# A sandwich of two transformer layers on eight cores: a ternary MLP in one pass over half-size tiles, and attention norms taken at the start of a block

## The chip, the cores and the metric

The kernel runs as one launch on the 8 cores of a Trainium2 chip. The batch of 16 samples (T = 2048 tokens, D = 1024) is split, two samples a core, and the cores do not exchange data. The metric is the device time of the slowest core in microseconds (us). Matrix products take bf16 operands and sum in fp32.

## The reference

Two sandwich layers stand one behind the other, each with an attention part and an MLP part; every part is normalised before and after and added to x. The change touches the MLP of the first layer and the attention of the second:

```python
    def _L0_ffn_ref(x, W_fc, ln_w, ln_b, W_proj):
...
            gamma = jnp.mean(jnp.abs(W)) + EPS
            Ws = W / gamma
            Wq = jnp.sign(Ws) * jnp.minimum(jnp.round(jnp.abs(Ws)), 1.0)
...
        h = jnp.einsum('btd,hd->bth', x, absmean(W_fc))
        h = jax.nn.gelu(h, approximate=False)
        h = layernorm(h, ln_w, ln_b)
        return jnp.einsum('bth,dh->btd', h, absmean(W_proj))

    def _L1_attn_ref(x_BSE, w_q, w_k, w_v, w_o):
...
        logits_BSHM = jnp.einsum('BSHK,BMHK->BSHM', q_BSHK, k_BMHK) / math.sqrt(Kq)
...
        probs_BSHM = jax.nn.softmax(logits_BSHM + mask, axis=3)
        out_BSHK = jnp.einsum('BSHM,BMHK->BSHK', probs_BSHM, v_BMHK)
        return jnp.einsum('BSHK,EHK->BSE', out_BSHK, w_o)
...
    x = x + _layernorm(_L0_attn_ref(_layernorm(x, axis=-1), ...
    x = x + _layernorm(_L0_ffn_ref(_layernorm(x, axis=-1), ...
    x = x + _layernorm(_L1_attn_ref(_layernorm(x, axis=-1), ...
    x = x + _layernorm(_L1_ffn_ref(_layernorm(x, axis=-1), ...
```

W_fc takes 1024 values to 4096 hidden ones and W_proj takes them back; both are made ternary (-1, 0, 1) on the chip. The attention is causal, with 16 heads of 64. The last part is a linear layer with routed low-rank additions.

## The kernel before

A small planner class (`Prog`) takes every operation with the buffers that it reads and writes, keeps one strict program order for each engine, and puts a semaphore wait wherever an operation depends on another engine. A dependency is on a whole buffer; one PSUM bank is one buffer. A second class (`Arena`) hands out SBUF addresses; two tensors at the same address wait for each other. So the order in which the code calls its stages is the order of work on each engine. Activations are kept transposed, D on the partitions and tokens on the free axis.

There are four phases, one after the other. Phase 1 (L242 to 629) is the first layer, in tiles of 256 tokens. Phase 2 (L651 to 960) is the MLP. Phase 3 (L964 to 1131) makes q, k and v. Phase 4 (L1135 to 1583) is the attention and the routed layer.

**Phase 2** works on tiles of `TT` = 512 tokens, eight a core, in two passes. First `quant` (L758 to 807) makes the ternary W_fc and keeps it in SBUF. Then comes the fc pass. `stA2` (L811) loads a tile of x (L816), casts it on ACT (L820), squares it on POOL (L822), calls `emit_ln_stats` and applies the norm on DVE (L825, L828). `stF2` (L832) has 256 matmuls (L836) in 32 groups of eight, each with a Gelu on ACT (L842) into the hidden buffer `hb`. `stH2` (L846) squares the hidden tensor on POOL (L849) into `h2b`, takes the statistics and normalises four groups on DVE: subtraction (L854), multiplication (L859) and eight `tensor_scalar` for scale and shift (L864), in place in `hb`. POOL stores the result to DRAM as `hl` (L870). The tensor `s1`, which the subtractions write, shares its address with `h2b`. `quant` then makes the ternary W_proj at the place of W_fc, and the projection pass follows: `stL2` loads `hl` (L905) and copies x to the output tensor within DRAM (L910), `stP2` has 256 matmuls a tile (L920) with copies on ACT (L926), and `stO2` takes the norm (L933 to L941) and adds the result to the output in DRAM with an accumulating DMA (L945).

`emit_ln_stats` (L684) is a chain: sums of the values in bank 4 (L689) and of the squares in bank 5 (L695) on PE; five small DVE operations on one partition (L700 to L712); Sqrt on ACT (L715); reciprocal on DVE (L718); two fp32 matmuls on PE that spread mean and reciprocal over the partitions (L721, L724); two copies out of PSUM on ACT (L727, L729). Phase 1 has the same chain (its last sums L354, its apply L409).

**Phase 4** goes over 2 samples and 4 query blocks `qb` of 512 tokens. A block scores against 4(qb + 1) blocks of 128 keys. For each of 16 heads `kload` (L1339) brings k into one of three buffers. `stH` (L1347) makes row 64 of q, a bound on the scores that keeps Exp in range: Square of q on ACT (L1375), a sum on PE (L1378), Sqrt on ACT (L1382), a multiplication by minus the largest norm of k on DVE (L1386). In block 0 it first finds that largest norm, with four rounds of Square on ACT (L1354), sum on PE (L1358) and maximum on DVE (L1362), then Sqrt (L1368). `stB_st` has the score matmuls (L1396), Exp (L1403) and the causal mask on POOL (L1407); `stB_pv` the products with v (L1417); `stB_fin` brings the softmax sum of the head before to a bf16 row on DVE (L1430), spreads it on PE (L1432), and makes its reciprocal as Ln (L1436), negation (L1440) and Exp (L1443) before the last multiplication (L1446). The head loop calls them so:

```
            kload(0)
            kload(1)
            stH(0)
            for h in range(H):
                if h + 2 < H:
                    kload(h + 2)
...
                if h + 1 < H:
                    stH(h + 1)
                stB_st(h, 0, nh)
                stB_pv(h, 0, nh)
```

Behind the heads a block has the output projection (L1471), two layer norms with copies out of PSUM on DVE (L1301, L1303; apply L1309, L1314), the routed layer, the residual (L1577) and the store (L1580).

Of the kernel before, what the change touches and what calls it, by code (L numbers as in the profile page):

```python
# [650 lines left out]
def emit_phase2(nc, P, A, dram, pb):  # L651
    TT = 512
# [30 lines left out]

    def emit_ln_stats(src_t, srcB, sq_t, sqB_, nchunks, tag):  # L684
        srcBl = srcB if isinstance(srcB, list) else [srcB]
        for c in range(nchunks):
            rb_ = srcBl[min(c * len(srcBl) // nchunks, len(srcBl) - 1)]
            P.op("tensor",
                 lambda e, c=c: e.matmul(pb[4][0][0:1, 0:TT], onesc[:, 0:1],  # L689
                                         ap3(src_t, c * TT, [[nchunks * TT, 128], [1, TT]]),  # L690
                                         start=(c == 0), stop=(c == nchunks - 1)),
                 reads=[rb_, onescB], writes=[pb[4][1]], tag=f"{tag}_sum")
        for c in range(nchunks):
            P.op("tensor",
                 lambda e, c=c: e.matmul(pb[5][0][0:1, 0:TT], onesc[:, 0:1],  # L695
                                         ap3(sq_t, c * TT, [[nchunks * TT, 128], [1, TT]]),
                                         start=(c == 0), stop=(c == nchunks - 1)),
                 reads=[sqB_, onescB], writes=[pb[5][1]], tag=f"{tag}_ssq")
        n = nchunks * 128
        P.op("vector", lambda e, n=n: e.tensor_scalar_mul(out=stat[0:1, 0:TT],  # L700
                                                          in0=pb[4][0][0:1, 0:TT], scalar1=1.0 / n),
             reads=[pb[4][1]], writes=[statB], tag=f"{tag}_mu")
        P.op("vector", lambda e, n=n: e.tensor_scalar_mul(out=stat[0:1, TT:2 * TT],
                                                          in0=pb[5][0][0:1, 0:TT], scalar1=1.0 / n),
             reads=[pb[5][1]], writes=[statB], tag=f"{tag}_ex2")
        P.op("vector", lambda e: e.tensor_mul(out=stat[0:1, 2 * TT:3 * TT],
                                              in0=stat[0:1, 0:TT], in1=stat[0:1, 0:TT]),
             reads=[statB], writes=[statB], tag=f"{tag}_musq")
        P.op("vector", lambda e: e.tensor_sub(out=stat[0:1, TT:2 * TT],
                                              in0=stat[0:1, TT:2 * TT], in1=stat[0:1, 2 * TT:3 * TT]),  # L710
             reads=[statB], writes=[statB], tag=f"{tag}_var")
        P.op("vector", lambda e: e.tensor_scalar_add(out=stat[0:1, TT:2 * TT],  # L712
                                                     in0=stat[0:1, TT:2 * TT], scalar1=LN_EPS),
             reads=[statB], writes=[statB], tag=f"{tag}_vee")
        P.op("scalar", lambda e: e.activation(out=stat[0:1, TT:2 * TT],  # L715
                                              in_=stat[0:1, TT:2 * TT], func=AF.Sqrt),
             reads=[statB], writes=[statB], tag=f"{tag}_sd")
        P.op("vector", lambda e: e.reciprocal(out=stat[0:1, 2 * TT:3 * TT],  # L718
                                              in_=stat[0:1, TT:2 * TT]),
             reads=[statB], writes=[statB], tag=f"{tag}_rstd")  # L720
        P.op("tensor", lambda e: e.matmul(pb[4][0][:, 0:TT], onesr[0:1, :],  # L721
                                          stat[0:1, 0:TT], start=True, stop=True),
             reads=[statB, onesrB], writes=[pb[4][1]], tag=f"{tag}_bmu")
        P.op("tensor", lambda e: e.matmul(pb[5][0][:, 0:TT], onesr[0:1, :],  # L724
                                          stat[0:1, 2 * TT:3 * TT], start=True, stop=True),
             reads=[statB, onesrB], writes=[pb[5][1]], tag=f"{tag}_brs")
        P.op("scalar", lambda e: e.copy(out=muB[:, :], in_=pb[4][0][:, 0:TT]),  # L727
             reads=[pb[4][1]], writes=[muBB], tag=f"{tag}_emu")
        P.op("scalar", lambda e: e.copy(out=rstdB[:, :], in_=pb[5][0][:, 0:TT]),  # L729
             reads=[pb[5][1]], writes=[rstdBB], tag=f"{tag}_ers")  # L730
# [223 lines left out]
    for ti in range(NT):  # L954
        stO2(ti)
        if ti + 1 < NT:
            stP2(ti + 1)
# [754 lines left out]
```

How the kernel before makes its waits and increments, by code:

```python
        def replay(ename, eng):  # L175
            for (o, needs_drain, ww) in streams[ename]:
                if needs_drain:
                    eng.drain()
                for key, val in ww:
                    eng.wait_ge(sems[key], val)
                ins = o.emit(eng)
                if o.kind == "dma":
                    ins.then_inc(sems[("dma", o.skey)], 16)
                elif o.inc_needed:
                    ins.then_inc(sems[("eng", o.eng)], 1)
            finals = {}
            for o in dma_by_queue[ename]:
                finals[o.skey] = skey_cnt[o.skey]
            for sk, v in finals.items():
                eng.wait_ge(sems[("dma", sk)], v)
```

## Time and profile before

| | us |
|---|---|
| two runs, median | 9991.33 |
| the two runs | 9957.4 and 10025.26 |
| the profiled execution, time | 9958.13 |
| its span on the slowest core (core 2) | 9956.6 |
| spans of the eight cores | 9937.1 to 9956.6 |
| PE busy | 4513.4 (45%) |
| DVE busy | 3367.5 (34%) |
| ACT busy | 2702.1 (27%) |
| POOL busy | 1473.3 (15%) |
| phase 1, phase 2, phase 3, phase 4 | 2699, 2850, 598, 3810 |

The engines are PE (matrix), DVE (vector), ACT (activations, tables), POOL and SP (the latter issues loads). Busy shares are means over a span of very different stages. The phases' times are read off the timeline by the first instructions of each. Every core does the same work, so one core stands for all.

### The profile page before, as it was taken

Reading aid. Unit: us, or ns where it says so; the run is one execution under the profiler, and the core shown is the slowest. Engines: PE = TensorE matmul, PEld = TensorE weight load, DVE = VectorE, ACT = ScalarE, POOL = GpSimd, SP = SyncE. Lnnn points to the kernel's source line nnn. Section 1 sums busy time; section 2 is a strip of 40 time slices with the busy share of each in tenths; the row PEclk is TensorE's granted clock in tenths of the full one; section 3 lists DMA queues with packets and bytes.
Section 4 is the critical chain, followed back from the end, with each engine's and each line's share of the span. In section 5 each row is a group of like instructions: output and inputs, shape, how many; then the busy total and the mean of one; then the engine's idle time right before and its main releaser. Section 6 shows DMA issues by size and latency. Waiting matters only on the chain.

```text
span 9956.6 us, 54875 instructions; the slowest of 8 cores (9937.1 to 9956.6 us)
## 1 busy us (share of the span) xinstructions
PE 4513.4 (45%) x16244; PEld 1759.0 (18%) x16244; DVE 3367.5 (34%) x3102; ACT 2702.1 (27%) x3861; POOL 1473.3 (15%) x836
## 2 busy tenths in 40 slices
...
GB/s 59 26 13 26 16 23 17 21 17 13 43 93 26 33 26 30 32 19 61 137 102 76 93 72 90 13 29 14 29 10 28 28 28 11 32 27 14 26 12 10
DMA packets 178382, 366.81 MB, mean 37 GB/s; under 512 B 9072, under 2 KB 82800, under 8 KB 176048
## 3 DMA queue, kind: packets, MB, share of 16 engines
...
q14 instruction: 145, 1.19, 0.0%
...
## 4 chain that ended last, share of the span: by engine, by line
PE 37%; DVE 25%; ACT 14%; issue 7%; POOL 6%; DMA 6%; ACTq 2%; DVEq 2%; POOLq 1%; SPq 0%
PE pb L1417 5%; PE pb L920 5%; PE pb L452 4%; PE pb L836 4%; PE pb L1396 4%; ACT p_ptb L1403 3%; POOL p_h2b L849 2%; ACTq L178 1%; DVE p_s L854 1%; DVE p_s L859 1%; DVE p_hb L864 1%; DMA x<-p_s 1%; DVEq L178 1%; PE pb L1471 1%; PE pb L1552 1%
## 5 line engine op out<-in xcount | busy, mean ns | idle before, releaser
L1396 PE MATMUL pb<-p_qa,p_khw 65*128 65x512 bf16 x1280 | 640.6, 558 | 659.0 <-ACT p_ptb L1403 466.5
L1403 ACT ACTIVATE p_ptb<-pb 128x512 bf16<-128x512 f32 x1280 | 697.9, 594 | 337.8 <-PE pb L1396 299.2
L836 PE MATMUL pb<-p_xln,p_wfq 128*128 128x512 bf16 x2048 | 480.8, 400 | 487.7 <-ACT p_hb L842 478.8
L1407 POOL TENSOR_SCALAR_AFFINE_SELECT p_ptb<-p_ptb 128x512 bf16<-128x512 bf16 x512 | 302.0, 612 | 2153.7 <-ACT p_ptb L1403 2149.8
L452 PE MATMUL pb<-p_xk,p_wk 128*128 128x256 bf16 x1024 | 196.8, 357 | 870.7 <-ACT p_k L463 836.6
L1417 PE MATMUL pb<-p_ptb,p_vse 128*65 128x512 bf16 x1280 | 564.9, 590 | 28.4 <-POOL p_ptb L1407 28.2
L920 PE MATMUL pb<-p2b_hl,p_wpq 128*128 128x512 bf16 x2048 | 461.1, 389 | 166.8 <-DMA p2b_hl<-hl 166.8
L1440 DVE TENSOR_SCALAR p_rbc<-p_rbc 64x512 f32<-64x512 f32 x128 | 53.6, 419 | 1375.2 <-ACT p_rbc L1436 1375.2
L700 DVE TENSOR_SCALAR p_stat<-pb 1x512 f32<-1x512 f32 x24 | 16.3, 679 | 1137.3 <-PE pb L689 1137.3
L836 PEld LDWEIGHTS pb<-p_xln,p_wfq 128*128 128x128 bf16 x2048 | 208.1, 102 | 768.6 <-issue 551.3
L1396 PEld LDWEIGHTS pb<-p_qa,p_khw 65*128 65x128 bf16 x1280 | 124.7, 106 | 1171.9 <-issue 1167.0
L589 PE MATMUL pb<-p_rw,p_wo 128*128 128x256 bf16 x1024 | 183.1, 339 | 227.7 <-ACT p_xb L595 131.7
L452 PEld LDWEIGHTS pb<-p_xk,p_wk 128*128 128x128 bf16 x1024 | 115.8, 122 | 957.8 <-issue 923.4
L920 PEld LDWEIGHTS pb<-p2b_hl,p_wpq 128*128 128x128 bf16 x2048 | 204.0, 100 | 430.5 <-issue 201.0
L1417 PEld LDWEIGHTS pb<-p_ptb,p_vse 128*65 128x65 bf16 x1280 | 206.0, 161 | 324.3 <-issue 316.0
L849 POOL TENSOR_TENSOR p_h2b<-p_hb 128x16384 bf16<-128x16384 bf16 x8 | 219.9, 27491 | 240.2 <-PE pb L689 216.4
L842 ACT ACTIVATE p_hb<-pb 128x512 bf16<-128x512 f32 x256 | 152.9, 597 | 293.0 <-PE pb L836 291.5
L565 DVE TENSOR_SCALAR p_s<-p_s 128x2048 f32<-128x2048 f32 x16 | 21.3, 1332 | 589.2 <-ACT p_s L563 589.2
L1378 PE MATMUL pb<-p_qsqb,p_ones 64*1 64x512 bf16 x128 | 70.2, 548 | 311.8 <-ACT p_qsqb L1375 311.8
L1403 ACT ACT_TABLE_LOAD x120 | 154.0, 1283 | 184.6 <-PE pb L1396 182.5
L1580 POOL DMA_DIRECT2D out<-p_x2t x8 | 7.3, 907 | 1329.5 <-DVE p_qa L1386 998.2
L1386 DVE TENSOR_SCALAR p_qa<-p_qa,p_mks 1x512 bf16<-1x512 bf16 x128 | 44.1, 345 | 456.9 <-ACT p_qa L1382 456.5
...
## 6 DMA issues: line engine op xcount, KB each, us to landing
...
p_khw<-kh SPq DMA_DIRECT2D x128, 256.0 KB, 3.5
p_xin<-x SPq DMA_DIRECT2D x16, 1024.0 KB, 5.4
x<-p_xin POOLq DMA_DIRECT2D x16, 1024.0 KB, 5.1
x<-p_s POOLq DMA_DIRECT2D x16, 1024.0 KB, 9.3
...
```

Source lines behind the costliest of these rows:

```text
L178: eng.drain()
L452: e.matmul(pb[bank][0][:, 0:TT], wt[:, ec * 1024 + dc * 128: ec * 1024 + dc * 128 + 128], src_t[:, ec * TT:(ec + 1) * TT], start=(ec == 0) ...
L589: P.op("tensor", lambda e, cc=cc, dc=dc, bank=bank, rw_=rw_: e.matmul(pb[bank][0][:, 0:TT], wob[:, dc * 1024 + cc * 128: dc * 1024 + cc * ...
L836: P.op("tensor", lambda e, hc=hc, ec=ec, bank=bank: e.matmul(pb[bank][0][:, 0:TT], wfq[:, ec * HFF + hc * 128: ec * HFF + hc * 128 + 128], ...
L842: P.op("scalar", lambda e, hc=hc, bank=bank: e.activation(out=hb[:, hc * TT:(hc + 1) * TT], in_=pb[bank][0][:, 0:TT], func=AF.Gelu), reads ...
L849: P.op("gpsimd", lambda e: e.tensor_mul(out=h2b[:, :], in0=hb[:, :], in1=hb[:, :]), reads=list(hbG), writes=[h2bB], tag=f"p2hsq{ti}")
L854: P.op("vector", lambda e, off=off: e.tensor_tensor(out=v3(s1, EC), in0=ap3(hb, off, [[HC * TT, 128], [TT, 8], [1, TT]]), in1=b3(muB, EC), ...
L920: P.op("tensor", lambda e, dc=dc, hc=hc, bank=bank, hl_=hl_: e.matmul(pb[bank][0][:, 0:TT], wpq[:, hc * D + dc * 128: hc * D + dc * 128 + ...
L1396: P.op("tensor", lambda e, h=h, km=km, kb=kb, bank=bank: e.matmul(pb[bank][0][:, 0:QB], kb[0:65, km * 128: km * 128 + 128], qa[0:65, h * Q ...
L1403: P.op("scalar", lambda e, pt=pt, bank=bank: e.activation(out=pt[:, :], in_=pb[bank][0][:, 0:QB], func=AF.Exp), reads=[pb[bank][1]], write ...
L1407: P.op("gpsimd", lambda e, pt=pt, km=km, qb=qb: e.affine_select(out=pt[:, :], in_=pt[:, :], pattern=[[1, QB]], compare_op=ALU.is_ge, fill=0.0,
L1417: P.op("tensor", lambda e, h=h, km=km, pt=pt, nk=nk128, ob=ob: e.matmul(ob[0][0:65, 0:QB], vse[:, (km * H + h) * 65: (km * H + h) * 65 + 6 ...
```

## The change

In phase 2 the tile is halved to `TT` = 256 (16 tiles), and the two passes become one. Both ternary weights stay in SBUF, 128 KB a partition together, and both are made before the first tile. A new stage `stC2` follows `stH2`: it projects straight from `hb` (banks 2 and 3), casts on DVE, takes the norm, adds the residual to the loaded x tile on DVE and stores that tile. The hidden tensor's way through DRAM, the copy of x within DRAM and the accumulating DMA are gone. In `emit_ln_stats` both sums stand in bank 4 and both broadcasts in bank 5. The cast of x goes from ACT to DVE. `h2b` now shares its address with the projection's output `xout`, no longer with `s1`.

In phase 4 `stH` is split. `knorm` finds the largest squared norm of k; in block 0 it runs for all 16 heads ahead of the head loop, with its own loads of k, and heads 0 and 1 are loaded again. `stHq` makes row 64 for four heads at once at a block's start, with one Square, four sums, one Sqrt of the product and one negation. The head loop has no norm left. The two copies of the layer norm's broadcasts go from DVE to ACT, and so does the cast of the softmax row.

```diff
-    TT = 512
+    TT = 256
...
     quant(wfc_h, wfc_b, EC, HFF, wfq, wfqB, "f")
+    quant(wpr_h, wpr_b, HC, D, wpq, wpqB, "p")
...
-        P.op("scalar", lambda e, xt=xt: e.copy(out=xb[:, :], in_=xt[:, :]),
+        P.op("vector", lambda e, xt=xt: e.tensor_copy(out=xb[:, :], in_=xt[:, :]),
...
-        P.dma("gpsimd", lambda e, d=dst: e.dma_start(
-                out=d, in_=ap3(hb, 0, [[HC * TT, 128], [TT, HC], [1, TT]])),
-              reads=list(hbG), writes=[hl_subs[ti]], tag=f"p2hst{ti}")
+    def stC2(ti):
...
+                P.op("tensor", lambda e, dc=dc, hc=hc, bank=bank: e.matmul(
+                        pb[bank][0][:, 0:TT],
+                        wpq[:, hc * D + dc * 128: hc * D + dc * 128 + 128],
+                        hb[:, hc * TT:(hc + 1) * TT],
...
+        P.op("vector", lambda e, xt=xt: e.tensor_add(out=xt[:, :], in0=xt[:, :], in1=s1[:, :]),
...
     for ti in range(NT):
         stH2(ti)
+        stC2(ti)
         if ti + 1 < NT:
             stF2(ti + 1)
         if ti + 2 < NT:
             stA2(ti + 2)
...
-            def stH(h):
+            def knorm(h):
...
+            def stHq(h4):
+                qs, qsB = qsq4
+                P.op("scalar", lambda e, h4=h4, qs=qs: e.activation(
+                        out=qs[:, :], in_=qa[0:64, h4 * QB: (h4 + 4) * QB], func=AF.Square),
...
+                for h in range(h4, h4 + 4):
...
+                    P.op("vector", lambda e, h=h, bank=bank: e.tensor_scalar_mul(
+                            out=qa[64:65, h * QB: h * QB + QB],
+                            in0=pb[bank][0][0:1, 0:QB],
+                            scalar1=mks[0:1, s * H + h: s * H + h + 1]),
...
-                        return e.tensor_copy(out=sr_[0:1, 0:QB], in_=ob[0][64:65, 0:QB])
-                P.op("vector", _cast, reads=[ob[1]], writes=[srB_], tag=f"{blk}_rs{h}")
+                        return e.copy(out=sr_[0:1, 0:QB], in_=ob[0][64:65, 0:QB])
+                P.op("scalar", _cast, reads=[ob[1]], writes=[srB_], tag=f"{blk}_rs{h}")
...
-            stH(0)
+            if qb == 0:
+                for h in range(H):
+                    if h + 2 < H:
+                        kload(h + 2)
+                    knorm(h)
+                kload(0)
+                kload(1)
+            for h4 in range(0, H, 4):
+                stHq(h4)
...
-                if h + 1 < H:
-                    stH(h + 1)
```

The order on PE in phase 2, one tile before: the fc (L836), the sums of the next x (L689, L695), its broadcasts (L721, L724), the hidden sums and their broadcasts, the next fc.

```order
L689 MATMUL pb<-p_xb,p_onesc 1x512 x8
L695 MATMUL pb<-p_sqx,p_onesc 1x512 x8
L721 MATMUL pb<-p_stat,p_onesr 128x512
L724 MATMUL pb<-p_stat,p_onesr 128x512
L689 MATMUL pb<-p_hb,p_onesc 1x512 x32
L695 MATMUL pb<-p_h2b,p_onesc 1x512 x32
L721 MATMUL pb<-p_stat,p_onesr 128x512
L724 MATMUL pb<-p_stat,p_onesr 128x512
L836 MATMUL pb<-p_xln,p_wfq 128x512 x256
```

The same place in the changed kernel (sums L763 and L769, broadcasts L795 and L798, projection L875):

```order
L763 MATMUL pb<-p_hb,p_onesc 1x256 x32
L769 MATMUL pb<-p_h2b,p_onesc 1x256 x32
L795 MATMUL pb<-p_stat,p_onesr 128x256
L798 MATMUL pb<-p_stat,p_onesr 128x256
L875 MATMUL pb<-p_hb,p_wpq 128x256 x256
L763 MATMUL pb<-p_xb,p_onesc 1x256 x8
L769 MATMUL pb<-p_sqx,p_onesc 1x256 x8
L795 MATMUL pb<-p_stat,p_onesr 128x256
L798 MATMUL pb<-p_stat,p_onesr 128x256
L836 MATMUL pb<-p_xln,p_wfq 128x256 x256
```

Between the hidden sums and the next fc now stand the projection of the same tile and a third chain of sums and broadcasts, with half as many columns in each matmul; the projection of before stood in a pass of its own, later.

The order on ACT in block 0 of phase 4, one head of before, from the Ln of one head to that of the next (`p_khw`: k; `p_mkrow`: its norms; `p_ptb`: probabilities; `p_rbc`: reciprocals):

```order
L1436 ACTIVATE p_rbc_175<-pb 64x512
L1443 ACTIVATE p_rbc_175<-p_rbc_175 64x512
L1354 ACTIVATE p_ksqb<-p_khw_149 64x512 x4
L1368 ACTIVATE p_mkrow_182<-p_mkrow_182 1x1
L1375 ACTIVATE p_qsqb<-p_qa 64x512
L1382 ACTIVATE p_qa<-pb 1x512
L1403 ACTIVATE p_ptb_154<-pb 128x512
L1403 ACTIVATE p_ptb_155<-pb 128x512
L1403 ACTIVATE p_ptb_156<-pb 128x512
L1403 ACTIVATE p_ptb_157<-pb 128x512
L1436 ACTIVATE p_rbc_176<-pb 64x512
```

The same in the changed kernel (Exp L1361, cast L1388, Ln L1394, Exp of the reciprocal L1401):

```order
L1394 ACTIVATE p_rbc_165<-pb 64x512
L1401 ACTIVATE p_rbc_165<-p_rbc_165 64x512
L1361 ACTIVATE p_ptb_144<-pb 128x512
L1361 ACTIVATE p_ptb_145<-pb 128x512
L1361 ACTIVATE p_ptb_146<-pb 128x512
L1361 ACTIVATE p_ptb_147<-pb 128x512
L1388 CAST p_srow_168<-pb 1x512
L1394 ACTIVATE p_rbc_166<-pb 64x512
L1401 ACTIVATE p_rbc_166<-p_rbc_166 64x512
```

The four squares of k, the Square of q and both Sqrt have left the head; the cast of the softmax row has come in behind the Exps and ahead of Ln. At the start of every block, behind the k norms in block 0, ACT has gained four pairs of a Square of 2048 elements (L1321) and a Sqrt of 2048 (L1337) ahead of the first Exp.

## Rows read from the trace of the kernel before

**Rows 1.** windows by stage, core 2: busy PE, PEld, DVE, ACT, POOL; PEclk; DMA share; GB/s
```profile
2699.00:2900.00 201.00, 28.59 (x66) 7.48 (x66) 55.05 (x18) 89.52 (x26) 5.15 (x9) 0.53 0.47 122
2900.00:4581.00 1681.00, 738.01 (x2752) 288.26 (x2752) 597.33 (x432) 227.70 (x328) 289.67 (x24) 0.69 0.08 27
4581.00:4846.00 265.00, 32.90 (x66) 4.12 (x66) 64.14 (x66) 101.47 (x97) 17.07 (x33) 0.50 0.42 107
4846.00:5549.00 703.00, 546.38 (x2210) 227.56 (x2211) 125.14 (x68) 81.47 (x97) 69.91 (x17) 0.85 0.41 99
...
6654.00:7062.00 408.00, 206.92 (x510) 60.95 (x510) 117.17 (x137) 168.19 (x248) 38.64 (x65) 0.60 0.08 23
```

**Rows 2.** timeline, one fc-pass tile: start, us, engine, line, operation, out<-in, count [idle before]
```profile
3342.27 1.73 POOL L870 DMA_DIRECT2D hl<-p_hb  x1 [76.52 <-DVE p_hb L864]
...
3360.00 54.63 PE L836 MATMUL pb<-p_xln,p_wfq 128*128 128x512 bf16 x240 [68.34 <-ACT p_hb L842]
...
3450.19 27.49 POOL L849 TENSOR_TENSOR p_h2b<-p_hb 128x16384 bf16<-128x16384 bf16 x1 [24.15 <-PE pb L689]
```

**Rows 3.** timeline of DVE in the same tile, a part of one hidden group
```profile
3501.39 4.42 DVE L859 TENSOR_TENSOR p_s<-p_s,p_rstdB 128x4096 f32<-128x4096 f32 x1 [0.16 <-issue]
3505.91 5.04 DVE L864 TENSOR_SCALAR p_hb<-p_s,p_lnw,p_lnb 128x512 bf16<-128x512 f32 x8
```

**Rows 4.** windows, the fc of that tile after its first 8 us
```profile
3368.00:3415.00 47.00, 46.63 (x217) 20.95 (x214) 0.00 (x0) 16.40 (x28) 0.00 (x0) 1.00 0.00 1
```

**Rows 5.** timeline of phase 1, 256 tokens a tile
```profile
1371.77 1.03 PE L452 MATMUL pb<-p_xv,p_wv 128*128 128x256 bf16 x8 [0.61 <-ACT p_v L463]
...
1409.78 1.86 PE L354 MATMUL pb<-p_sqx,p_onesc 128*1 128x256 bf16 x8 [12.37 <-POOL p_sqx L405]
...
1419.12 2.29 DVE L409 TENSOR_TENSOR p_s<-p_xin,p_muB 128x2048 f32<-128x2048 f32 x1 [1.97 <-ACT p_muB L386]
```

**Rows 6.** DMA issues: count, KB each, median us from issue to landing
```profile
p_khw<-kh SPq DMA_DIRECT2D x128, 256.0 KB, 3.5
p_xin<-x SPq DMA_DIRECT2D x16, 1024.0 KB, 5.4
```

**Rows 7.** timeline of the attention, qb 1, heads with the next head's norm
```profile
6758.80 0.40 PE L1432 MATMUL pb<-p_srow,p_onesrb 1*64 1x512 bf16 x1
...
6761.04 0.61 ACT L1375 ACTIVATE p_qsqb<-p_qa 64x512 bf16<-64x512 bf16 x1
...
6764.36 1.28 ACT L1403 ACT_TABLE_LOAD   x1
...
6765.65 1.08 ACT L1403 ACTIVATE p_ptb<-pb 128x512 bf16<-128x512 f32 x2
...
6773.72 0.63 PE L1432 MATMUL pb<-p_srow,p_onesrb 1*64 1x512 bf16 x1
```

**Rows 8.** timeline, the last heads of the same block
```profile
6877.62 0.44 PE L1432 MATMUL pb<-p_srow,p_onesrb 1*64 1x512 bf16 x1
...
6888.12 0.40 PE L1432 MATMUL pb<-p_srow,p_onesrb 1*64 1x512 bf16 x1
```

**Rows 9.** timeline, qb 0, one head's norms up to its first Exp
```profile
6402.84 0.61 ACT L1354 ACTIVATE p_ksqb<-p_khw 64x512 bf16<-64x512 bf16 x1
...
6407.39 0.63 ACT L1354 ACTIVATE p_ksqb<-p_khw 64x512 bf16<-64x512 bf16 x1 [0.93 <-PE pb L1358]
...
6414.69 1.09 ACT L1403 ACTIVATE p_ptb<-pb 128x512 bf16<-128x512 f32 x2
```

**Rows 10.** timeline, the end of block qb 1 and the start of qb 2
```profile
7036.08 0.69 DVE L1301 COPY p_muB<-pb 128x512 f32<-128x512 f32 x1 [2.29 <-PE pb L1295]
...
7038.57 2.29 DVE L1309 TENSOR_TENSOR p_s<-p_fout,p_muB 128x2048 f32<-128x2048 f32 x1
...
7048.42 4.43 DVE L1577 TENSOR_TENSOR p_x2t<-p_x2t,p_fout 128x4096 f32<-128x4096 f32 x1
...
7072.84 1.08 ACT L1403 ACTIVATE p_ptb<-pb 128x512 bf16<-128x512 f32 x2
```

More of the change, by code:

```diff
@@ L675, in emit_phase2 @@
     rstdB, rstdBB = A.alloc("p2_rstdB", 128, TT, F32)
-    P.op("vector", lambda e: e.memset(onesr[:, :], 1.0), writes=[onesrB], tag="p2ones_r")
-    P.op("vector", lambda e: e.memset(onesc[:, :], 1.0), writes=[onescB], tag="p2ones_c")
-    P.dma("sync", lambda e: e.dma_start(out=lnw[:, :], in_=lnw_h.ap()),
-          reads=[lnw_b], writes=[lnwB], tag="lnw_ld")
-    P.dma("sync", lambda e: e.dma_start(out=lnb[:, :], in_=lnb_h.ap()),
-          reads=[lnb_b], writes=[lnbB], tag="lnb_ld")
[L684 to L730, printed above, removed]
@@ L811, in stA2, with b3, v3 @@
+    def b3(t, nch, off=0):
+        return ap3(t, off, [[TT, 128], [0, nch], [1, TT]])
+    def v3(t, nch, off=0):
+        return ap3(t, off, [[nch * TT, 128], [TT, nch], [1, TT]])
     def stA2(ti):
@@ L915, in stP2 @@
-    def stP2(ti):
-        hl_, hlB_ = hlin[ti % 2]
-        for dc in range(EC):
-            bank = 2 + dc % 2
-            for hc in range(HC):
-                P.op("tensor", lambda e, dc=dc, hc=hc, bank=bank, hl_=hl_: e.matmul(
-                        pb[bank][0][:, 0:TT],
-                        wpq[:, hc * D + dc * 128: hc * D + dc * 128 + 128],
-                        hl_[:, hc * TT:(hc + 1) * TT],
-                        start=(hc == 0), stop=(hc == HC - 1)),
-                     reads=[wpqB, hlB_], writes=[pb[bank][1]], tag=f"p2pj{ti}_{dc}_{hc}")
-            P.op("scalar", lambda e, dc=dc, bank=bank: e.copy(
-                    out=xout[:, dc * TT:(dc + 1) * TT], in_=pb[bank][0][:, 0:TT]),
-                 reads=[pb[bank][1]], writes=[xoutB], tag=f"p2pe{ti}_{dc}")
@@ L951, in emit_phase2 @@
-    stL2(0)
-    stP2(0)
-    stL2(1)
[L954 to L957, printed above, removed]
-        if ti + 2 < NT:
-            stL2(ti + 2)
     A.reset(base)
```

243 lines of the change are left out of this document (131 added, 112 removed).

## The prediction

> **What bounds the kernel now.** I read the windows of the stages first. In none of them is an engine busy throughout: in the fc pass of phase 2 (1681 us) PE works 738 us, DVE 597 and POOL 290; in a block of the attention (408 us) PE works 207, ACT 168 and DVE 117 [rows 1]. So chains bound it, work handed from engine to engine, and a change is worth what it takes out of a chain. The two weight stages (201 and 265 us) and the projection pass (703 us, PE busy 546) complete phase 2: 2850 us.
>
> Then the timeline of one 512-token tile of the fc pass; eight tiles make the pass, some 210 us each. The fc takes 54.6 us. POOL later squares the hidden tensor (27.5 us), DVE normalises it in four groups, POOL stores it, and only then may Gelu write the hidden buffer again: from the store's issue at 3342.27 to the next fc's start at 3360.00 pass 17.7 us [rows 2]. One group on DVE is a subtraction and a multiplication of 4.4 us and eight scale-and-shift instructions (5.0 us), 14.2 with the gaps [rows 3]. Of PE's clock the rows show 2.4 GHz in the fc (granted share 1.00; 217 matmuls of 512 columns in 46.6 us, 0.215 each) [rows 4] and a mean of 0.69 over the pass [rows 1].
>
> In the attention I read the timeline of heads. With the next head's norm in the loop, the reciprocal broadcasts L1432 of two heads lie 14.92 us apart; between them ACT goes through Square, a wait for PE, a table load, Sqrt and a second table load, 4.61 us from Square's start to the first Exp [rows 7]. The last heads of a block have no norm left to do, and there the same two instructions are 10.50 us apart [rows 8].
>
> **Phase 2, a tile of 256 tokens.** I lay one cycle out along PE, from the end of an fc.
> - Sums of the next tile's x and the chain to its broadcast. In phase 1, whose tiles have 256 tokens, the apply on DVE starts 7.5 us after the last sum's end (1409.78 + 1.86 to 1419.12) [rows 5], a table load of 1.28 included. With two times eight matmuls ahead (1.9 us at 2.4 GHz, two times 0.86) and the second broadcast behind, PE is free again at about 10.1.
> - 64 hidden sums. Eight 256-column matmuls took 1.86 us at 1.2 GHz and 1.03 at 2.4, to the end of the last [rows 5]; so 7 to 15 us, of which I take 9.6: 19.7. POOL's square is halved to 13.8, beside these, done at 14.4: hidden, and uncovered if it took over 5 us longer.
> - Chain to DVE, 7.5: 27.3.
> - Four DVE groups. Subtraction and multiplication took 2.29 us at half the size [rows 5]. A 256-wide scale-and-shift is in no row: 0.63 (the 512-wide pitch [rows 3]) and 0.315 (half) bound it, and I take 0.49. A group is 2.38 + 2.38 + 8 x 0.49 = 8.65 us, four are 34.6: 61.9. The matmuls of the first output chunk follow group by group beneath.
> - 232 projection matmuls after the last group: 0.108 each (half of 0.215), 25.0, and about 2.6 for a slow start (the fc of before lost 54.6 - 240 x 0.215 = 3.0): 89.5.
> - Copy 0.5, the cast now on DVE 1.3, POOL's square 3.6, sums 1.9, chain to the end of both broadcasts 7.0: 103.9. All of it lies on PE's path, since the next fc is queued behind these sums and broadcasts. Subtraction, multiplication, residual and store follow beside that fc.
> - The fc, 256 x 0.108 + 2.7 = 30.3: a cycle of 134.2.
>
> Before, 256 tokens cost (1681 + 703)/16 = 149.0 [rows 1]. The halved tile alone would lose, as every chain is paid twice as often, but the hidden store and reload, the DRAM copy and the second pass's own waits go, and 14.8 us a tile are left. Beside the cycles stand the weights (466, less some 20 for a first load that no longer waits at a pass's start; 0 to 40), a first tile of 24.5 (load 5.4, cast 1.3, square 3.6, sums 2, chain 7.5, apply 4.7), its fc and a tail of 9.5: 446 + 24.5 + 30.3 + 16 x 103.9 + 15 x 30.3 + 9.5 = 2627. **Phase 2: -223.**
>
> DMA: the x of the tile after next goes into a buffer that the last store must have left. That store and load, 1 MB each (5.4 us for a load [rows 6]), start after the residual add, 7 us into the fc, and with cast and square end some 7 us before the fc does: none of it counts.
>
> Bounds: the scale-and-shift moves the sum by 512 x (-0.175 to +0.14) = -90 to +72 us, the hidden sums by 16 x (-2.6 to +5.3) = -42 to +85.
>
> A page speaks on the table loads: the Trainium skill ("ScalarE: Activation LUTs", What ACT_TABLE_LOAD costs) gives 1283 ns for a load and 1380 ns more for a drain. The trace agrees with the first and shows no drain: Exp starts 1.29 us after the load does [rows 7]. By the page each tile's load ahead of Sqrt would cost 16 x 1.38 = 22 us more in all.
>
> **Attention.** Norms leave the loop for the block's start; four heads share one Square, one Sqrt and one negation.
> - Blocks qb 1 to 3: 14 heads have a norm inside the loop (head 0's and 1's already stand ahead of the first scores). 14.92 - 10.50 = 4.42 us each, 61.9 a block. At the start each group of four heads is Square of 2048 elements (between 0.61, one head's [rows 7], and 2.44; I take 1.9), a sum on PE 0.6, four multiplications from PSUM (0.69 for a copy of that shape [rows 10]), Sqrt 1.9 and 0.6 of handing over: 7.75; the first group's Square and handing over lie beside earlier work, so 28.3 for the four, and a table load. Today the first Exp comes at 7072.84, 20.0 us after the residual add of the block before ends (7048.42 + 4.43) [rows 10], a time set by the store, the load of x2t and that of k. 28.3 + 1.3 reaches over it by 9.6. Net 52.3, six blocks: -314.
> - Block qb 0: a head's k-norm and q-norm take from 6402.84 to 6414.69, 11.85 us [rows 9]; 14 of them are 166. Hoisted, the 16 k-norms still run one after the other, four squares each of 1.52 us (6402.84 to 6407.39 is three) [rows 9]: 98, with the loads of k (3.5 us [rows 6], three buffers) beneath. 98 + 28.3 + 1.3, less the 20 of the present start with its two heads, is 108, and with 4 for the wait at the second load of heads 0 and 1 it is 112. Net 54, two blocks: -108.
> - The layer norms' copies go from DVE to ACT: the subtraction at 7038.57 could have started when the first copy ended, 7036.77 [rows 10], as DVE no longer waits in line for the second. 1.75 each, 24 of them: -42.
> - The row cast goes from DVE to ACT, behind the next head's Exps and ahead of Ln. There ACT waits for the broadcast anyway, which on PE stands behind that head's projections. Cost 0; if it came onto the chain, 0.6 x 128 = 77.
>
> **Attention: -464.** Sum: -223 - 464 = -687 from the profiled execution's 9958. That is 33 below the median of the two runs (9991) and agrees with the faster of them (9957), so I forecast **9270**.
>
> **The rivals.**
> - *A: PE stays at 1.2 GHz in the halved tile*, its 256-column bursts being shorter between pauses. Then the fc costs 256 x 0.215 = 55, 25 more than forecast; the projection 232 x 0.108 = 25 less the slow start counted, 22; the sums 4: 51 us a tile, 816 in all, **10,085**, slower than before. It decides from 43 us a tile, which takes five sixths of the matmuls. For it: phase 2's mean clock of 0.69, and the slow start of every burst. Against: in phase 1, groups of eight 256-column matmuls, with a pause after each, ran at 1.03 us [rows 5], and here 256 stand in a row. The Trainium skill ("TensorE: Matmul & The Clock Gate", HAM oscillation) says that a kernel whose matmuls stop for data again and again starts each burst at 1.2 GHz; the stages' means of 0.50 to 0.85 agree with it.
> - *B: the last heads aren't like the others.* If the norm lay partly beneath the loads of k and the projections, only half of 4.42 comes back: 186 less, and in qb 0 some 35 less, **9490**. For it: ACT's waits may move rather than vanish. Against: rows 8 hold a whole head with its scores and Exps.
> - *C: PE is granted 2.4 GHz in the head loop*, once the waits are gone. 207 us of PE in a block at a mean of 0.60 [rows 1] would be 124 at full clock; if a third of these 83 us lies on the chain, 28 a block, 220 in all: **9050**. For it: shorter pauses. Against: ACT still has to answer every pair of score matmuls.
> - *D: the cast on ACT delays each head*, 77: **9350**, near the forecast.
>
> **How the numbers follow.** Forecast 0.55, A 0.04, B 0.13, C 0.15, D 0.13. The bounds of phase 2 span 9140 to 9430, B and C reach 9490 and 9050; 9050 to 9480 leaves out A, half of B, a part of C and the far ends, some 0.2. A measurement of this kernel tells about 2% from no change, so faster means below 9759. Everything but A and a stack of several misses is there: faster 0.92, same 0.04, slower 0.04.
>
> **What would show it.** Right: fc starts some 134 us apart; the projection's last 232 matmuls in under 30 us; a scale-and-shift of 0.49; the broadcasts of qb 1's heads at 10.5 us; one Exp table load at a block's start instead of one a head; the first Exp 30 us behind the residual add. Wrong: groups of eight fc matmuls at 1.7 us throughout; qb 1's heads still over 13 us apart; fc waiting for x; a phase 2 over 2750 us.

## The result and the profile after

The changed kernel takes 9481.68 us (median of 11 runs, 9461.19 to 9567.71) against 9971.41 for the kernel before: a ratio of 0.9513, with a 95% interval of 0.9484 to 0.9543. It is faster by 490 us where 687 were forecast, and 2 us above the forecast range of 9050 to 9480. In the profiled run of this kernel, and in some of its variants' runs, the cores of one die were granted a lower clock than the others (here 0.649 to 0.654 against 0.661) and took longer (here about 1%), so the lines below come from cores on the other die, and variants are compared by their tile cycle where the times alone don't decide.

The windows by stage on core 5 (span 9480.0 us); the columns are those of [rows 1]:

```profile
2690.00:3163.00 473.00, 66.91 (x152) 14.34 (x152) 128.45 (x93) 189.35 (x125) 25.56 (x42) 0.51 0.43 109
3163.00:5507.00 2344.00, 1327.41 (x9901) 1034.41 (x9902) 1067.21 (x1036) 335.87 (x814) 349.09 (x63) 0.73 0.05 15
...
6573.00:6924.00 351.00, 200.82 (x510) 60.72 (x510) 110.09 (x119) 143.07 (x218) 38.78 (x65) 0.64 0.10 27
```

The first row is both weight stages and the first tile's norm, the second the sixteen tiles, the third block qb 1 of the attention. Phase 2 takes 473 + 2344 = 2817 us. It took 2850 [rows 1], so 33 are saved where 223 were forecast. The block takes 351 us instead of 408 [rows 1], as forecast. What is missing is missing in the tiles.

The timeline of one tile on the same core, from fc start to fc start, with the statistics ahead of it:

```profile
4179.90 0.41 DVE L780 TENSOR_TENSOR p_stat<-p_stat 1x256 f32<-1x256 f32 x1
...
4185.64 3.59 PE L836 MATMUL pb<-p_xln,p_wfq 128*128 128x256 bf16 x16
...
4189.43 27.30 PE L836 MATMUL pb<-p_xln,p_wfq 128*128 128x256 bf16 x240 [0.20 <-ACT p_hb L842]
...
4216.65 1.03 PE L763 MATMUL pb<-p_xb,p_onesc 128*1 128x256 bf16 x8
...
4217.35 13.84 POOL L847 TENSOR_TENSOR p_h2b<-p_hb 128x8192 bf16<-128x8192 bf16 x1 [7.69 <-ACT p_hb L842]
...
4218.67 0.41 DVE L774 TENSOR_SCALAR p_stat<-pb 1x256 f32<-1x256 f32 x1 [12.82 <-PE pb L769]
...
4219.68 11.78 DVE L780 TENSOR_TENSOR p_stat<-p_stat 1x256 f32<-1x256 f32 x1
4231.54 0.41 DVE L783 TENSOR_TENSOR p_stat<-p_stat 1x256 f32<-1x256 f32 x1
4232.02 0.28 DVE L786 TENSOR_SCALAR p_stat<-p_stat 1x256 f32<-1x256 f32 x1
...
4238.05 5.85 PE L763 MATMUL pb<-p_hb,p_onesc 128*1 128x256 bf16 x32
...
4243.73 3.66 PE L769 MATMUL pb<-p_h2b,p_onesc 128*1 128x256 bf16 x32
...
4254.99 2.29 DVE L852 TENSOR_TENSOR p_s<-p_hb,p_muB 128x2048 f32<-128x2048 bf16 x1 [2.86 <-ACT p_muB L801]
...
4259.90 3.98 DVE L862 TENSOR_SCALAR p_hb<-p_s,p_lnw,p_lnb 128x256 bf16<-128x256 f32 x8 [0.16 <-issue]
...
4290.57 27.04 PE L875 MATMUL pb<-p_hb,p_wpq 128*128 128x256 bf16 x232 [7.00 <-DVE p_hb L862]
...
4332.07 3.21 PE L836 MATMUL pb<-p_xln,p_wfq 128*128 128x256 bf16 x16
```

The cycle is 4332.07 - 4185.64 = 146.4 us, not 134.2. The last eight sums for x start at 4217.5, and DVE makes the mean and the mean square from PSUM in 0.41 us each. Then L780, which squares the 256 means on one partition and takes 0.41 us elsewhere (4179.90), takes **11.78 us**. It ends at 4231.46; POOL's square of the hidden tensor, L847, runs from 4217.35 to 4231.19. All that follows on PE waits: the hidden sums start 21.4 us after the fc's end (4216.65), where 10.1 was forecast. On every core 15 of the 48 runs of L780 take 11 to 12 us, one in each tile but the last, which has no next x.

Two neighbouring heads inside block qb 1 of the attention after the change (broadcast L1390, cast L1388, Ln L1394):

```profile
6641.19 0.63 PE L1390 MATMUL pb<-p_srow,p_onesrb 1*64 1x512 bf16 x1
...
6649.18 0.58 ACT L1388 CAST p_srow<-pb 1x512 bf16<-1x512 f32 x1
...
6651.74 0.63 PE L1390 MATMUL pb<-p_srow,p_onesrb 1*64 1x512 bf16 x1
...
6652.47 0.59 ACT L1394 ACTIVATE p_rbc<-pb 64x512 f32<-64x512 f32 x1 [2.72 <-PE pb L1390]
```

Two heads lie 10.55 us apart, where it was 14.92 with the norm [rows 7] and 10.50 without [rows 8]. The cast on ACT, at 6649.18, ends 2 us ahead of the broadcast: it stands beside the products with v on PE. The start of block qb 2:

```profile
6919.85 4.42 DVE L1541 TENSOR_TENSOR p_x2t<-p_x2t,p_fout 128x4096 f32<-128x4096 f32 x1
...
6927.39 1.91 ACT L1337 ACTIVATE p_qa<-p_qa 1x2048 bf16<-1x2048 bf16 x1 [13.73 <-DVE p_qa L1332]
...
6935.42 1.91 ACT L1337 ACTIVATE p_qa<-p_qa 1x2048 bf16<-1x2048 bf16 x1 [4.08 <-DVE p_qa L1332]
...
6953.43 1.28 ACT L1361 ACT_TABLE_LOAD   x1
...
6954.72 1.09 ACT L1361 ACTIVATE p_ptb<-pb 128x512 bf16<-128x512 f32 x2
```

A Sqrt of four heads comes every 8.0 us (forecast 7.75), one table load follows, and the first Exp starts 30.4 us after the residual's end (6919.85 + 4.42), where 29.6 was forecast; it was 20.0 [rows 10].

### The profile page after: what moved, and what is told of

Read it like the earlier page. It is cut to its first block, busy times and chain, and to the rows that moved or that the text cites. A ratio compares the mean times of both kernels' runs of the same rounds, so it can differ in the third digit from the quotient of the medians.

```text
span 9566.2 us, 66964 instructions; the slowest of 8 cores (9454.3 to 9566.2 us)
## 1 busy us (share of the span) xinstructions
PE 4659.6 (49%) x21204; PEld 2336.1 (24%) x21204; DVE 3660.5 (38%) x3470; ACT 2513.5 (26%) x3981; POOL 1466.0 (15%) x860
## 4 chain that ended last, share of the span: by engine, by line
PE 39%; DVE 29%; ACT 13%; issue 7%; DMA 4%; POOL 4%; DVEq 2%; POOLq 1%; ACTq 1%; SPq 0%
PE pb L836 5%; PE pb L875 5%; PE pb L1375 5%; PE pb L452 5%; PE pb L1354 3%; ACT p_ptb L1361 3%; DVE p_hb L862 2%; DVE p_stat L780 2%; DVEq L178 2%; DVE p_s L852 2%; DVE p_s L857 2%; DMA x<-p_s 1%; PE pb L1435 1%; PE pb L1516 1%; DVE p_s L434 1%
## 5 line engine op out<-in xcount | busy, mean ns | idle before, releaser
L875 PE MATMUL pb<-p_hb,p_wpq 128*128 128x256 bf16 x4096 | 573.8, 313 | 489.9 <-DVE p_hb L862 489.9
L1361 ACT ACTIVATE p_ptb<-pb 128x512 bf16<-128x512 f32 x1280 | 697.9, 593 | 361.5 <-PE pb L1354 316.8
L875 PEld LDWEIGHTS pb<-p_hb,p_wpq 128*128 128x128 bf16 x4096 | 448.8, 111 | 621.5 <-issue 522.6
L836 PE MATMUL pb<-p_xln,p_wfq 128*128 128x256 bf16 x4096 | 538.4, 303 | 9.1 <-DVE p_xln L828 5.5
L836 PEld LDWEIGHTS pb<-p_xln,p_wfq 128*128 128x128 bf16 x4096 | 439.0, 108 | 114.1 <-issue 27.0
L881 ACT COPY p_xout<-pb 128x256 f32<-128x256 f32 x128 | 47.7, 373 | 1011.9 <-PE pb L875 1011.9
L886 POOL TENSOR_TENSOR p_sqx<-p_xb 128x2048 bf16<-128x2048 bf16 x16 | 57.6, 3598 | 1463.0 <-DVE p_xb L884 1367.7
L842 ACT ACTIVATE p_hb<-pb 128x256 bf16<-128x256 f32 x512 | 196.9, 385 | 301.1 <-PE pb L836 297.7
L795 PE MATMUL pb<-p_stat,p_onesr 1*128 1x256 f32 x96 | 56.7, 692 | 424.7 <-DVE p_stat L792 424.7
L847 POOL TENSOR_TENSOR p_h2b<-p_hb 128x8192 bf16<-128x8192 bf16 x16 | 221.4, 13838 | 200.6 <-ACT p_hb L842 173.0
L862 DVE TENSOR_SCALAR p_hb<-p_s,p_lnw,p_lnb 128x256 bf16<-128x256 f32 x512 | 211.1, 412 | 52.1 <-issue 4.6
```

What stands on the lines that cost most here:

```text
L836: P.op("tensor", lambda e, hc=hc, ec=ec, bank=bank: e.matmul(pb[bank][0][:, 0:TT], wfq[:, ec * HFF + hc * 128: ec * HFF + hc * 128 + 128], ...
L842: P.op("scalar", lambda e, hc=hc, bank=bank: e.activation(out=hb[:, hc * TT:(hc + 1) * TT], in_=pb[bank][0][:, 0:TT], func=AF.Gelu), reads ...
L847: P.op("gpsimd", lambda e: e.tensor_mul(out=h2b[:, :], in0=hb[:, :], in1=hb[:, :]), reads=list(hbG), writes=[h2bB], tag=f"p2hsq{ti}")
L862: P.op("vector", lambda e, hc=hc, j=j: e.tensor_scalar(out=hb[:, hc * TT:(hc + 1) * TT], in0=s1[:, j * TT:(j + 1) * TT], scalar1=lnw[:, hc ...
L875: P.op("tensor", lambda e, dc=dc, hc=hc, bank=bank: e.matmul(pb[bank][0][:, 0:TT], wpq[:, hc * D + dc * 128: hc * D + dc * 128 + 128], hb[ ...
L1361: P.op("scalar", lambda e, pt=pt, bank=bank: e.activation(out=pt[:, :], in_=pb[bank][0][:, 0:QB], func=AF.Exp), reads=[pb[bank][1]], write ...
```

## The experiments

There were three theories on the missing 190 us. A tensor_tensor is a DVE instruction with two tensor inputs, a tensor_scalar one with a single tensor input. **P**: L780 has two inputs in SBUF and stands still until POOL's square, which reads SBUF and started a little earlier, has ended; every tile pays 11 us. **Q**: the instruction is held up by something else that ends at that time (a late wait, the buffer's layout). **R**: the stall lies beneath POOL's square, which the hidden sums need anyway, so that little would be won without it. The table has every run; its first two tell which part of the change fell short. The last column is the median distance from one fc's start to the next, on a core at the pace of most.

| run | us | ratio to before (95%) | fc to fc, us |
|---|---|---|---|
| phase 2 alone | 9946.02 | 0.9917 to 0.9981 | 146.5 |
| attention alone | 9505.16 | 0.9456 to 0.9533 | |
| PSUM inputs (b1) | 9421.41 | 0.9425 to 0.9471 | 143.2 |
| square in quarters (b2) | 9364.12 | 0.9344 to 0.9402 | 136.5 |
| old address (b3) | 9530.33 | 0.9538 to 0.9570 | 151.0 |
| b1 and b2 (b4) | 9296.72 | 0.9260 to 0.9338 | 133.1 |
| changed kernel again | 9582.88 | 0.9537 to 0.9624 | 146.5 |
| eps on ACT (d1) | 9268.33 | 0.9252 to 0.9307 | 133.2 |
| d1 and quarters (d2) | 9335.06 | 0.9298 to 0.9376 | 133.1 |
| d2, shift on ACT (e1) | 9347.11 | 0.9332 to 0.9409 | 136.5 |
| cast on DVE (c1) | 9579.58 | 0.9510 to 0.9605 | 146.5 |
| copies on DVE (c2) | 9490.57 | 0.9447 to 0.9517 | 146.5 |

**One part each.** The kernel before with `emit_phase2` or with `emit_phase4` of the changed kernel.

> The kernel before with the change of phase 2 alone (tiles of 256, one pass), attention as before. By the profiles of before and after, phase 2's forecast gain of 223 us lost about 12 us in each of 16 cycles: 20 to 45 us are left, 9930 to 9950, the same within the noise. If the attention's part fell short instead and phase 2 gave its 223: 9750.

> The kernel before with the change of the attention alone, phase 2 as before. By the profiles the attention gave what was forecast, 464: about 9505. If phase 2 had given its 223 and the attention the rest: 9700.

They took 9946 and 9505: the attention gave about its 464, phase 2 between 0.2 and 0.8%, and its tiles have the same cycle of 146.5 us. So the attention's sum stands and phase 2's does not.

**PSUM inputs (b1).** Square of the mean, variance and epsilon of phase 2's statistics:

```diff
...
-        P.op("vector", lambda e: e.tensor_mul(out=stat[0:1, 2 * TT:3 * TT],
-                                              in0=stat[0:1, 0:TT], in1=stat[0:1, 0:TT]),
...
-        P.op("vector", lambda e: e.tensor_sub(out=stat[0:1, 3 * TT:4 * TT],
-                                              in0=stat[0:1, TT:2 * TT], in1=stat[0:1, 2 * TT:3 * TT]),
...
+        P.op("vector", lambda e: e.tensor_tensor(out=stat[0:1, 2 * TT:3 * TT],
+                                                 in0=pb[4][0][0:1, 0:TT],
+                                                 in1=stat[0:1, 0:TT], op=ALU.mult),
...
+        P.op("vector", lambda e: e.tensor_tensor(out=stat[0:1, 3 * TT:4 * TT],
+                                                 in0=pb[4][0][0:1, TT:2 * TT],
+                                                 in1=stat[0:1, 2 * TT:3 * TT], op=ALU.subtract),
...
+                                                      in0=stat[0:1, 3 * TT:4 * TT],
+                                                      scalar1=1.0 / n, scalar2=LN_EPS,
+                                                      op0=ALU.mult, op1=ALU.add),
...
```

> The changed kernel, but in phase 2's statistics the square of the mean and the variance take one input from PSUM (the raw sums in bank 4) instead of two from SBUF; the copy of the squares' mean goes. Theory P (in the changed kernel DVE's first tensor_tensor with two SBUF inputs stands still until POOL's square of the hidden tensor, started a little earlier, ends; this puts 11 us on every tile's path): the square of the mean takes 0.4 to 0.5 us, fc starts come 135.5 us apart instead of 146.5, the time is 9481 - 16 x 11 = 9305. Rival Q (the instruction is slow there for a reason that isn't POOL, such as a late wait or the place of the statistics in the buffer): the 11 us stay with it or move to the variance, 9480. Rival R (the stall lies beneath POOL's square, which the hidden sums need anyway): the stall goes, the sums wait in its place, 9430 to 9480.

The cycle fell by 3 us only, and the time is 9421 where P had 9305. The timeline on core 3:

```profile
4204.56 13.84 POOL L848 TENSOR_TENSOR p_h2b<-p_hb 128x8192 bf16<-128x8192 bf16 x1 [6.82 <-ACT p_hb L843]
...
4206.39 0.41 DVE L777 TENSOR_TENSOR p_stat<-pb,p_stat 1x256 f32<-1x256 f32 x1
4206.89 0.41 DVE L781 TENSOR_TENSOR p_stat<-pb,p_stat 1x256 f32<-1x256 f32 x1
4207.39 11.14 DVE L785 TENSOR_SCALAR p_stat<-p_stat 1x256 f32<-1x256 f32 x1
```

With one input in PSUM both tensor_tensor take 0.41 us beside the running square. The next instruction, from SBUF to SBUF with a single input, now waits 11.14 us, until 4218.53; POOL ends at 4218.40. P as I had put it was too narrow, and Q was not yet excluded, since a stall that moves on looks like a late wait. The Trainium skill ("SBUF — State Buffer", Who interferes with whom) says more than P did: DVE and GpSimd (POOL) share one pair of SBUF ports, whichever starts first has it for its whole instruction, and the other waits; a DVE instruction with two SBUF inputs meets a GpSimd instruction that reads SBUF there, and a DVE instruction in a two-port mode, which tensor_scalar has, meets it too. The rows agree with it: L780 has two SBUF inputs, and the tensor_scalar that waited takes 0.28 us elsewhere (4232.02 above), where those of the same size from PSUM take 0.41 (4218.67). That it runs in a two-port mode is read from this difference and not shown otherwise.

**Square in quarters (b2) and the old address (b3).** In b2 `stF2` squares a quarter behind each eight Gelus, and the load, cast and square of the next x move between its second and third quarter; in b3 `s1` has the address of `h2b` and `xout` its own.

```diff
+            if hc % 8 == 7:
+                g = hc // 8
+                P.op("gpsimd", lambda e, g=g: e.tensor_mul(
...
     h2b, h2bB = A.alloc("p2_h2b", 128, HC * TT, BF16)
     A.reset(m2)
-    xout, xoutB = A.alloc("p2_xout", 128, EC * TT, F32)
+    s1, s1B = A.alloc("p2_s1", 128, EC * TT, F32)
...
```

> The changed kernel, but POOL squares the hidden tensor in four quarters, each behind its eight Gelus, so that three of them lie beside the fc; the load, cast and square of the next x stand between the second and third quarter. Theory P: the last quarter ends 3.5 to 4 us after the fc, the square of the mean waits 1 to 1.5 us instead of 11, fc starts are 136 to 137 us apart, the time is about 9320. Rival Q: the 11 us stay, 9480. Rival R: the sums no longer wait for the square either, 9300; so this run alone doesn't tell R from P, the one with PSUM inputs does.

> The changed kernel, but the squared hidden tensor shares its address with s1 again, as in the kernel before, so POOL's square can start only when DVE has applied the norm of x. Theory P: the square of the mean takes 0.4 us, the apply ends some 15 us after the fc, the square runs from 15 to 29, the hidden squares' sums end at about 33 instead of 31: cycle 148 to 149, time 9500 to 9520, the same within the noise though the stall is gone. Rival Q: the 11 us stay and the square comes behind them, cycle 158, 9670. Rival R: as P.

The timelines of b2 and of b3, core 1 of each:

```profile
4275.08 3.60 POOL L850 TENSOR_TENSOR p_h2b<-p_hb 128x2048 bf16<-128x2048 bf16 x1 [1.67 <-ACT p_hb L845]
...
4277.41 1.54 DVE L780 TENSOR_TENSOR p_stat<-p_stat 1x256 f32<-1x256 f32 x1
4279.03 0.41 DVE L783 TENSOR_TENSOR p_stat<-p_stat 1x256 f32<-1x256 f32 x1
```

```profile
4244.98 0.41 DVE L780 TENSOR_TENSOR p_stat<-p_stat 1x256 f32<-1x256 f32 x1
...
4257.51 13.84 POOL L847 TENSOR_TENSOR p_h2b<-p_hb 128x8192 bf16<-128x8192 bf16 x1 [21.82 <-DVE p_xln L828]
...
4271.69 6.26 PE L769 MATMUL pb<-p_h2b,p_onesc 128*1 128x256 bf16 x32 [13.82 <-POOL p_h2b L847]
```

In b2 the last quarter ends at 4278.68 and the square of the mean at 4278.95, after 1.54 us: the stall shrinks with POOL's work, to the end of which it sticks. The cycle is that of P (136 to 137). In b3 POOL starts only after the apply, the square of the mean takes 0.41, and PE waits 13.8 us for the square instead. That is against Q (158), and the cycle of 151 shows that the stall was one of two ways to pay for the same square. It is 2 us above P's 149, and the 32 sums of squares behind the wait took 6.26 us, where they take 3.66 in the changed kernel.

**Both (b4).** The edits of b1 and b2 together.

> The PSUM inputs and the quarters together. Theory P: nothing in the chain meets POOL's square any more; fc starts 135 us apart, time 9300, at most 20 below the better of the two alone. Rival Q: 9480. Rival R: 9300.

The cycle is 133.1 us (P had 135) and the time 9297 (9300). The quarters also show the wait the other way round. On core 4 of b4:

```profile
4290.10 3.59 POOL L851 TENSOR_TENSOR p_h2b<-p_hb 128x2048 bf16<-128x2048 bf16 x1 [4.45 <-PE pb L840]
...
4295.31 1.23 DVE L821 CAST p_xb<-p_xin 128x2048 bf16<-128x2048 f32 x1 [11.11 <-DMA p_xin<-x]
4295.36 4.64 POOL L851 TENSOR_TENSOR p_h2b<-p_hb 128x2048 bf16<-128x2048 bf16 x1 [1.67 <-ACT p_hb L846]
```

Here DVE's cast of x starts first, and the quarter that POOL starts 0.05 us later takes 4.64 us instead of 3.59. Six quarters on this core start within such a cast and take 3.89 to 4.64 us; the other 58 take 3.60.

**The changed kernel again, and eps on ACT (d1).** On top of b1:

```diff
...
-                                                      scalar1=1.0 / n, scalar2=LN_EPS,
-                                                      op0=ALU.mult, op1=ALU.add),
...
-                                              in_=stat[0:1, 3 * TT:4 * TT], func=AF.Sqrt),
+                                                   in_=stat[0:1, 3 * TT:4 * TT], func=AF.Sqrt,
+                                                   scale=1.0 / n, bias=epst[0:1, 0:1]),
```

> The changed kernel itself, for a time beside the three that follow: 9480, fc starts 146.5 us apart.

> As with the PSUM inputs, where the stall of 11 us moved to the next instruction, the scale-and-add of the variance from SBUF to SBUF; here that instruction is gone too: scale and epsilon go into Sqrt on ACT. Between the sums of x and its apply DVE then has no tensor_tensor with two SBUF inputs and no short tensor_scalar from SBUF to SBUF. Theory P: no instruction of the chain stands still, its broadcasts end 9 us after the fc instead of 20; the subtraction of the apply now waits for POOL, some 5 us, beside the hidden sums; fc starts 132 to 133 us apart, 9421 - 16 x 11 = 9245. Rival Q (DVE or the chain waits at that moment for something other than POOL's use of SBUF): the stall moves on to the reciprocal or the broadcasts, 9400. Rival R (the hidden sums take the stall's place): the squares' sums start only at 14.4 anyway, gain under 60, 9370 to 9400.

```profile
4261.65 13.84 POOL L846 TENSOR_TENSOR p_h2b<-p_hb 128x8192 bf16<-128x8192 bf16 x1 [6.79 <-ACT p_hb L841]
...
4263.98 0.41 DVE L783 TENSOR_TENSOR p_stat<-pb,p_stat 1x256 f32<-1x256 f32 x1
...
4266.38 1.74 DVE L791 RECIPROCAL p_stat<-p_stat 1x256 f32<-1x256 f32 x1 [1.98 <-ACT p_stat L787]
...
4270.87 6.77 DVE L824 TENSOR_TENSOR p_s<-p_xin,p_muB 128x2048 f32<-128x2048 f32 x1 [2.75 <-ACT p_muB L800]
...
4277.80 2.29 DVE L827 TENSOR_TENSOR p_xln<-p_s,p_rstdB 128x2048 bf16<-128x2048 f32 x1 [0.16 <-issue]
...
4289.33 2.29 DVE L856 TENSOR_TENSOR p_s<-p_s,p_rstdB 128x2048 f32<-128x2048 f32 x1 [0.16 <-issue]
```

This is core 5 of d1. The chain goes through beside POOL's whole square (4261.65 to 4275.49): tensor_tensor with a PSUM input 0.41, reciprocal 1.74. The next instruction with two SBUF inputs, the apply's subtraction, waits: 6.77 us instead of 2.29, and it ends 2.15 us after POOL does. It has time, beside the hidden sums, which start 9.3 us after the fc's end (4260.96 to 4270.23) instead of 21.4. The cycle is 133.2, where P had 132 to 133: 13.3 less than in the changed kernel, 200 us in the fifteen cycles. The time is 9268, where P had 9245. Against the changed kernel again, the times give 315 us; the spans of cores 0 to 3, at the same granted clock in both (0.662 to 0.667), are 9439 to 9462 there and 9228 to 9256 here and give 209 in the mean. Q falls, since nothing in the chain waits for anything else, and R, since the hidden sums did not take the stall's place.

**d2 and e1.** d1 with the quarters, and that with every second scale-and-shift as an Identity activation on ACT.

> Scale and epsilon in Sqrt and the square in four quarters together. Theory P: against the quarters with PSUM inputs (cycle 133.1) three times 0.4 and a rest of 0.6 go: 131.3, and 9297 - 29 = 9268; against the whole square with the same chain no more than 20 us, as there only the apply waits, which has time. Rival Q: 9400. Rival R: 9270, and 100 below the whole square.

> The one before, with every second scale-and-shift of the hidden norm on ACT instead of DVE. If the four DVE groups set the pace between the hidden sums and the last projection matmuls (35.5 us of the cycle), each group falls from 8.87 to some 6.9 and the cycle by 8: 123.5, 9268 - 126 = 9140. If PE's waits at 1.2 GHz between the groups or ACT's hand-over take it back: 9230.

d2's cycle is 133.1 on six of its eight cores, that of d1; the 1.8 us below b4 that P expected from the shorter chain don't show. Its 9335 holds cycles of up to 145 us on several cores, in which the fc and the last projection matmuls take some 5 us more each (on core 2, 35.5 and 32.7 instead of 30.2 and 27.5), so it is no better than d1 and not shown to be worse. e1 went the wrong way: 136.5 where 123.5 was forecast. Core 1 of e1:

```profile
4307.31 0.60 ACT L872 ACTIVATE p_hb<-p_s,p_lnb,p_lnw 128x256 bf16<-128x256 f32 x1 [5.25 <-DVE p_hb L877]
4308.01 0.41 DVE L877 TENSOR_SCALAR p_hb<-p_s,p_lnw,p_lnb 128x256 bf16<-128x256 f32 x1 [0.80 <-ACT p_hb L872]
4308.52 0.60 ACT L872 ACTIVATE p_hb<-p_s,p_lnb,p_lnw 128x256 bf16<-128x256 f32 x1 [0.61 <-DVE p_hb L877]
```

ACT and DVE take turns: each instruction starts after the other's, because the planner sees both write the same group's buffer. So e1 doesn't tell what the DVE groups are worth; that stays open.

**The two moves to ACT in the attention (c1, c2).**

```diff
...
-                P.op("scalar", _cast, reads=[ob[1]], writes=[srB_], tag=f"{blk}_rs{h}")
+                P.op("vector", _cast, reads=[ob[1]], writes=[srB_], tag=f"{blk}_rs{h}")
...
-        P.op("scalar", lambda e: e.copy(out=muB[:, :], in_=pb[6][0][:, 0:QB]),
+        P.op("vector", lambda e: e.tensor_copy(out=muB[:, :], in_=pb[6][0][:, 0:QB]),
...
```

> The changed kernel with the cast of the softmax row back on DVE. Forecast: the cast on ACT costs nothing, as ACT waits there anyway: 9481, within 15. Rival D: the cast on ACT lies on the head's chain, 0.6 x 128 = 77 less without it, 9405.

> The changed kernel with the attention's two layer-norm copies back on DVE. Forecast: 24 x 1.75 = 42 more, 9523, a ratio to the kernel before that is 0.004 higher. If the copies were beside other work: 9481.

The times alone don't tell these apart from the changed kernel. The residual adds do (L1577 before, L1541 after; count, durations in ns, first and last start): of the kernel before on core 2, of the changed kernel on core 5, of c1 on core 0 and of c2 on core 5:

```profile
L1577 DVE TENSOR_TENSOR p_x2t<-p_x2t,p_fout x8: 4425/4426/4426, 6640.6 to 9942.6; 128x4096 f32<-128x4096 f32 x8
```

```profile
L1541 DVE TENSOR_TENSOR p_x2t<-p_x2t,p_fout x8: 4424/4424/4426, 6568.4 to 9466.1; 128x4096 f32<-128x4096 f32 x8
```

```profile
L1541 DVE TENSOR_TENSOR p_x2t<-p_x2t,p_fout x8: 4425/4425/4426, 6539.0 to 9450.6; 128x4096 f32<-128x4096 f32 x8
```

```profile
L1541 DVE TENSOR_TENSOR p_x2t<-p_x2t,p_fout x8: 4424/4426/4426, 6554.2 to 9473.5; 128x4096 f32<-128x4096 f32 x8
```

Seven blocks take 3302.0 us before, then 2897.7, 2911.6 and 2919.3. Over all eight cores the changed kernel again has 2897 to 2907, c1 2912 to 2918 and c2 2918 to 2925. Without the cast on ACT the blocks are 14 us longer and not 77 shorter, so rival D falls. But the 14 are no price per head: in c1 the blocks qb 1 are 1 to 4 us shorter than in the changed kernel and the blocks qb 2 longer, and cores of the changed kernel's first run reach 2911 too. The copies on ACT save 22, some 25 in eight blocks, where I had put 42 (24 norms: a block has three with these copies, where the section on the kernel before speaks of two).

## Why the prediction was right and wrong

- **The weights and the first tile**: 473 us, forecast 446 + 24.5. Right.
- **"Sums of the next tile's x and the chain to its broadcast ... PE is free again at about 10.1"** is the step that failed: it was 21.4. The bullet after it held the error: POOL's square "beside these, done at 14.4: hidden, and uncovered if it took over 5 us longer". I asked only whether the hidden sums would wait for POOL's result. They don't; but DVE, in the middle of the x chain, waited for POOL itself, a wait that the sum put at nothing. It happens in the fifteen tiles that have a next x: 15 x 11.3 = 170 of the 190 that phase 2 fell short. Another 15 are the rest of the cycle (146.4 - 134.2 - 11.3 = 0.9 a tile). Phase 2's 2817 us are also over the 2750 that the prediction named as a sign of being wrong. What let the square start so early is the moved address: with `s1` in the same place as `h2b`, the square comes behind the apply, as b3 shows.
- **The rest of the cycle** came as laid out, measured and (in brackets) forecast: hidden sums 9.3 us (9.6), chain to DVE 7.6 (7.5), four groups 35.6 (34.6; a scale-and-shift 0.50 where I took 0.49), 232 projection matmuls 27.0 (27.6), tail 14.5 (14.4), fc 31.0 (30.3). With the stall gone, d1's 133.2 stands beside the forecast 134.2. The hidden sums (9.6 out of 7 to 15) and the scale-and-shift (0.49 out of 0.315 to 0.63) were picked between wide bounds, so that both came out so close is in part luck. One reading of [rows 2] was off without weight: at 3360.00 not the fc starts but its last 240 matmuls (the first 16 ran at 3285.82, ahead of the wait for the store), and the sum used the 54.6 us as those of 240.
- **The attention**: 464 forecast; with this part alone the spans are 9474 to 9502 against 9937 to 9957, some 455 less, and the ratio makes it 466 to 542. Right: the seven blocks between the residual adds lost 404 us, and the forecast for these seven is 6 x 52.3 + 54 + 21 x 1.75 = 405. Heads and block starts came out within a microsecond; the copies were sized 17 us too high and the cast some 14 too low, and that these two cancel is luck.
- **The rivals**: A did not happen (after a slow start of 3.59 us for the first 16 fc matmuls the other 240 take 27.30 us, 0.114 each), nor B (two heads lie 10.55 us apart), nor C (the granted clock in block qb 1 went from 0.60 to 0.64 only), nor D (c1). What did happen was none of them, though it was in reach: the order put DVE's two-input instructions beside a POOL instruction of 13.8 us, and I weighed only one of POOL's effects.
